# The order of row fetches and scatters in GpSimd's queue, in the expert stage of a graph layer

**Trace summary.** How to read it: one execution, slowest core, us unless ns; L and a number is a source line. 1 busy time by engine, 2 the same in 40 slices (tenths; PEclk the granted TensorE clock), 3 DMA queues, 4 the chain that set the end, 5 groups by cost and what they waited for, 6 DMA issues and landing times. The chain is left out here.

```text
span 2533.5 us, 37522 instructions
## 1 busy us (share of the span) xinstructions
PE 2023.5 (80%) x11060; PEld 1728.4 (68%) x11060; DVE 1808.5 (71%) x3550; ACT 761.6 (30%) x1591; POOL 1324.4 (52%) x1134
## 2 busy tenths in 40 slices
PE   4665477777755788888888888894799999999997
PEld 2544244444445577777777777694699999999997
DVE  9677566667667566666666666648788888888885
ACT  1443000000001111111111111123366666666664
POOL 0000477777767366666666666500355556566663
PEclk9787688999978799999998999957899999999999
DMA  5233255555565333333333333235378787787884
GB/s 180 85 111 118 67 163 156 158 154 153 153 206 179 95 106 115 99 107 110 112 109 111 109 115 106 82 102 172 110 214 217 218 219 215 212 220 217 222 216 89
DMA packets 261057, 374.06 MB, mean 148 GB/s; under 512 B 37864, under 2 KB 214125, under 8 KB 260942
## 3 DMA queue, kind: packets, MB, share of 16 engines
q1 hardware_dynamic: 192084, 222.96, 28.1%
q0 software_dynamic: 64096, 145.69, 22.2%
q10 hardware_dynamic: 4762, 4.06, 0.5%
HBM read 305.54 MB, written 67.05 MB: 147 GB/s over the span
## 5 line engine op out<-in xcount | busy, mean ns | idle before, releaser
L479 POOL DMA_INDIRECT b_arena<-gt_d,b_idx x880 | 898.4, 1021 | 455.8 <-issue 238.7
L710 DVE TENSOR_TENSOR g_acc<-g_acc,b_bank 128x256 f32 x880 | 368.5, 419 | 408.2 <-PE b_bank L1126 296.5
L1126 PE MATMUL b_bank<-b_arena,b_hot 128*128 128x256 f32 x1760 | 472.2, 412 | 143.3 <-DVE g_acc L710 128.2
L1126 PEld LDWEIGHTS b_bank<-b_arena,b_hot 128*128 128x128 f32 x1760 | 349.0, 204 | 232.5 <-issue 96.8
L1620 POOL DMA_INDIRECT out<-b_yw,r_slot_row x112 | 206.7, 1846 | 277.2 <-DVE b_yw L1746 260.1
L1654 PE MATMUL b_bank<-b_part 128*128 128x256 f32 x2688 | 334.2, 284 | 3.7 <-DVE b_part L1750 3.7
L1654 PEld LDWEIGHTS b_bank<-b_part 128*128 128x128 f32 x2688 | 329.2, 193 | 4.0 <-issue 4.0
L1707 ACT ACTIVATE b_hT<-b_bank,w_vec 128x256 f32<-128x256 f32 x448 | 225.1, 502 | 205.6 <-PE b_bank L1654 204.3
L1668 PE MATMUL b_bank<-b_w_hi,b_part 128*128 128x256 f32 x896 | 257.9, 288 | 0.0
L1668 PE MATMUL b_bank<-b_w_lo,b_part 128*128 128x256 f32 x896 | 253.4, 283 | 0.0
L1668 PE MATMUL b_bank<-b_w_hi,b_h_lo 128*128 128x256 f32 x896 | 253.3, 283 | 0.0
(11 more groups left out here) (299 smaller groups left out, 2948.5 us busy)
## 6 DMA issues: line engine op xcount, KB each, us to landing
w_E<-in_ffn_W SPq DMA_DIRECT2D x112, 1024.0 KB, 6.8
b_arena<-gt_d,b_idx POOLq DMA_INDIRECT x880, 2.8
w_b2e<-in_ffn_b SPq DMA_DIRECT2D x56, 128.0 KB, 3.3
g_acc<-in_x SPq DMA_DIRECT2D x7, 896.0 KB, 16.4
xn_d<-b_groups SPq DMA_DIRECT2D x49, 128.0 KB, 1.8
xT_d<-b_groups SPq DMA_DIRECT2D x49, 128.0 KB, 1.8
gt_d<-g_acc SPq DMA_DIRECT2D x49, 128.0 KB, 1.8
b_groups<-xT_d SPq DMA_DIRECT2D x49, 128.0 KB, 3.5
```

Source lines behind the costliest of these rows:

```text
L479: pool.indirect_dma_start(out=rows[:, i % RING], out_offset=None, in_=gt_d, in_offset=bass.IndirectOffsetOnAxis(ap=idx_s[:, i:i + 1], axis ...
L710: v.tensor_tensor(tile, tile, item_bank(i), ALU.add).then_inc(added, 1)
L1126: pe.matmul(item_bank(i), hot[:, i // UNIT % 2, i % UNIT], rows[:, i % RING], start=True, stop=True).then_inc(summed, 1)
```

**Timings so far.**

- median of 3 runs: 2539.24 us (2538.15 to 2543.28)
- the profiled execution's own time: 2535.34 us
- its span in the trace: 2533.5 us
- busy: TensorE, VectorE, ScalarE, GpSimd: 80%, 71%, 30%, 52%
- fetches (L1611): 108 timed, 1.88 us each on GpSimd
- scatters (L1620): 112 timed, 1.85 us each on GpSimd

**Computes.**

```python
def _L0_ffn_ref(x, Wr, br, ln_g, ln_b, W1, b1, W2, b2):
    B, S, D = x.shape                       # 1, 6250, 256
    ...
    probs = jax.nn.softmax(xt @ Wr + br, axis=-1)
    top_p, top_idx = jax.lax.top_k(probs, 2)
    weights = top_p / top_p.sum(axis=-1, keepdims=True)
    ...                                     # xn: xt, normalized
    xe = xn[None, :, :] * ln_g[:, None, :] + ln_b[:, None, :]
    h = jax.nn.gelu(jnp.einsum('end,edh->enh', xe, W1) + b1[:, None, :], approximate=False)   # 1024 wide
    y = jnp.einsum('enh,ehd->end', h, W2) + b2[:, None, :]
    y_tok = jnp.transpose(y, (1, 0, 2))
    sel = jnp.take_along_axis(y_tok, top_idx[:, :, None], axis=1)
    out = (weights[:, :, None] * sel).sum(axis=1)
x = x + _L0_ffn_ref(_layernorm(x, axis=-1)[None], ...)[0]
```

**Patch.** For each tile t, the two fetches for tile t+3 are put in front of the two scatters of tile t. All waits, buffers and instructions stay the same. The first fetches, ahead of the loop, stay those of tile 2 (tiles 0 and 1 are fetched before the stage).

```diff
                 for n in range(2):
                     fetch(2, n)
                 for t in range(ETILES):
                     for n in range(2):
+                        fetch(t + 3, n)
+                    for n in range(2):
                         send(t, n)
-                    for n in range(2):
-                        fetch(t + 3, n)
                 pool.wait_ge(y_sent, 32 * ETILES)
```

**Outcome.** The kernel now needs 1.6% less time.

The changed kernel takes 2502.88 us (median of 4 runs, 2494.98 to 2508.33) against 2541.06 us before (4 runs, 2538.15 to 2543.28). The ratio is 0.9841, with a 95% interval of 0.982 to 0.9862. The medians stand 38 us apart, and the ratio comes to 40 us of 2541. Forecast were 29 us less, and 37 at most (2539 to 2502).

What follows compares the result with a forecast made beforehand. The prediction took TensorE to pace the expert stage, idle for late rows: some 54 turns at 0.56 us give 30 us, less 1 us for VectorE, so 2539 - 29 = 2510 us, range 2502 to 2527.

Steps and rivals of the forecast that it cites:

- TensorE paces the stage, and it lacks one wait: Expert stage: TensorE busy 94.87 us of 100, lacking nearly only the transposes' wait for fetched rows, 28.6 us over 51 tiles.
- The chain of waits behind the idle time: Expert stage: transposes, second scatter, two fetches, 8.41 us of transfer, transposes again; two tiles go round in about 25.6 us.
- The fetches get a whole tile of lead: GpSimd's queue: fetches still issue at about 2122.8, but their rows are needed a whole tile, some 12.7 us, later.
- Nothing new turns up, and VectorE has hardly any room: Expert stage: nothing is added and the wait goes; VectorE has about 11 us of work a tile.
- The 1 us that was taken off for VectorE: Expert stage: 1 us less gain because VectorE has hardly any room, leaving 29 us.
- The fear on the other side: Expert stage: wait returns for VectorE's splits or weight loads, scatter-to-landing costs a little; about 2546 us; slower, chance 0.03.
- 54 turns at 0.56 us a tile: Transposes at the head of each expert-stage turn: removing their idle wait for fetched rows gives 30 us.
- The tile without waits: Expert stage: a tile with rows already there takes 12.12 us, between two first scatters, against 12.7 in the mean.

**Why the time fell by more than was forecast.**

**The cause.** TensorE waited in front of its transposes for rows whose fetch was issued too late, behind two scatters that wait for the previous result. With the fetches in front of the scatters these waits, 30.8 us in 39 places as the profile counts them, fall to none, and the time from one tile to the next falls from 12.70 to 11.97 us: 40.0 us over 55 tiles, which is the measured 40 us of the ratio 0.9841 (38 between the medians). Holding the fetches back by 2.34 us on GpSimd, with a fill of an unused tile in front of them, cost 46 us in the old order and nothing in the new one. A kernel in the new order whose fetches also wait for the weighed output, as the scatters do, so that they gain no tile of lead, took 2499.3 us, the whole gain.

What "too late" means stands in the timeline of the kernel before, here the rows of ScalarE, VectorE and GpSimd after the transposes at 2107.18:

```profile
2108.01 1.02 ACT L1697 ACTIVATE b_xeT<-b_bank,w_vec 128x256 f32<-128x256 f32 x2 [1.16 <-PE b_bank L1641]
2108.93 1.91 ACT L1715 ACTIVATE b_w_hi<-w_E 128x2048 fp32r<-128x2048 f32 x1
2110.96 2.29 DVE L1750 TENSOR_TENSOR b_w_lo<-w_E,b_w_hi 128x2048 fp32r<-128x2048 f32 x1 [0.74 <-ACT b_w_hi L1715]
2111.42 3.09 POOL L1611 DMA_INDIRECT r_xs<-z_d,r_slot_row  x1 [0.30 <-issue]
2113.17 1.22 DVE L1753 CAST b_part<-w_E 128x2048 fp32r<-128x2048 f32 x1
```

The second fetch of a tile falls into VectorE's subtraction and cast, and ends at 2114.51, 0.12 us after the cast. So it is in 44 of 54 tiles: the fetch starts 4.23 to 4.96 us after the transposes before it, and wherever in that stretch it starts, it ends 0.12 us after the cast, 7.27 to 7.35 us after those transposes. In front of the rows' transposes TensorE then stands idle in 40 of the 44, for 0.07 to 1.59 us. In eight other tiles the fetch starts 2.46 to 3.70 us after the transposes and takes 0.98 us, and TensorE is never idle for its rows. The rows of the first fetch had landed 4.0 us before they were needed, in the median of the 44. VectorE's cast follows the transposes through ScalarE's work, so this is a loop of one tile: at 2107.18 the transposes, 7.33 us to the end of the fetch, 5.32 us until its rows have landed, 0.12 us, the next transposes at 2119.95, 12.77 us in sum. The change takes the rows out of it: the fetch is still drawn out (2.36 us at 2114.12 in the kernel after), but its rows have a tile's time left. In the kernels where fetches and scatters alternate, or where the fetches stand in front but wait for the weighed output, the fetch is through before the subtraction starts. No run took VectorE's cast away, so that without it the old order would be as fast is not shown.

**TensorE paces the stage, and it lacks one wait.** Right. After the change TensorE is busy all of 100 us, and its chain of waits holds nothing but its own matmuls.

**The chain of waits behind the idle time.** The forecast took it from transposes over the second scatter and two fetches through 8.41 us of transfer to transposes, two tiles in 25.6 us. That the fetches stand too late behind the scatters is right. The rest is misread: the chain goes from one tile's transposes to the next one's, 12.77 us, the program has no wait of the second scatter on the transposes (its gap of 0.30 us is the same after the change, where the profile puts it down to no wait), and 3.09 of the 8.41 us are GpSimd still at work on the fetch until VectorE's cast is over. The forecast's time was worked out from the idle time and not from this chain, so the misreading did not move it.

**The fetches get a whole tile of lead.** Right as a description, since the fetches behind the scatters of t are now those of t+4, and 2.34 us more of delay there did no harm. But it was not what the gain needed: fetches that start some 4.3 us sooner, ahead of the two scatters' time on GpSimd, were enough, and with one fetch of a tile put in front of the scatters and the other left behind them, which starts some 1.3 us sooner, a tile already took 12.01 us.

**Nothing new turns up, and VectorE has hardly any room.** Nothing did. VectorE went from 86.66 to 91.97 us of 100 and DMA from 0.79 to 0.85, and neither makes TensorE wait. The 1 us that was taken off for VectorE was not lost. The fear on the other side, that full resources would bring the wait back, had no share in the result. The scatters were as fast as before: 5.7 us to landing in the median from 1850 to 2440 us, against 5.5.

**The size: the term that failed.** The forecast took 54 turns at 0.56 us a tile, the idle time that the profile puts in front of the transposes, or 30 us, as all that late rows cost. This term was too small. The true cost of late rows was 12.70 - 11.97 = 0.73 us a tile, 40 us for 55 tiles. Two things were left out. First, idle time is counted from the modelled end of the matmul before. Where nothing waits, the next one starts well before that end, as in TensorE's timeline of the kernel after:

```profile
2108.22 1.12 PE L1654 MATMUL b_bank<-b_part 128*128 128x256 f32 x8
2109.18 0.60 PE L1641 MATMUL b_bank<-g_ident,r_xs 128*128 128x128 f32 x4
2109.54 0.36 PE L1668 MATMUL b_bank<-b_w_hi,b_part 128*128 128x256 f32 x1
```

The transposes start at 2109.18, 0.16 us ahead of the end 2109.34 of the matmuls before. So each wait costs 0.16 us more than its idle time says: 39 x 0.16 = 6.2 us, and shorter waits show no idle time at all. Second, after a wait the pipeline fills anew. In TensorE's timeline of the kernel before, one such wait:

```profile
2118.23 1.12 PE L1654 MATMUL b_bank<-b_part 128*128 128x256 f32 x8
2119.95 0.65 PE L1641 MATMUL b_bank<-g_ident,r_xs 128*128 128x128 f32 x4 [0.60 <-DMA r_xs<-z_d,r_slot_row]
2120.36 0.36 PE L1668 MATMUL b_bank<-b_w_hi,b_part 128*128 128x256 f32 x1
```

From the transposes to the first product are 0.41 us instead of 0.36, 2 us over 39 waits. The row says 0.60 us of idle time; from the eight matmuls to the first product it is 2.13 us here and 1.32 us in the kernel after, 0.81 us more. Idle time of 30.8 us, 6.2 and 2 make 39 us of the 40.

The Trainium skill warns in "Perfetto Trace Analysis", under "Identifying the Most-Contended Engine", that matmul busy time is a bad measure of how close TensorE is to its limit, because pipelined instructions look smaller in the trace. The trace agrees in a small way: TensorE was busy 94.87 us of 100 before, 5% idle, and it had 0.73 of 12.70 us, 6%, to give, and counting its matmuls says it better (785 in 100 us against 839).

**The tile without waits was read from the wrong pair.** Two scatters 12.12 us apart were taken for a tile whose rows were there in time, which seemed to confirm 0.56 us. The real figure is 11.94 us, from one transposition to the next in the kernel after. The pair before still held a short wait that the idle time does not show: the transposes beside it stand 12.14 us apart (2374.34 to 2386.48) with no idle time in front of the later ones.

**What to carry to other kernels.**

On an engine that issues transfers in order, put those whose condition is met early in front of those that wait for the newest result, and check each loop that the order closes: putting both fetches between the two scatters made the next tile's first scatter, and the fetches behind it, wait for the landing of the second, and gained nothing. Little lead is needed: fetches that started 1.3 to 4.3 us sooner brought the gain. Look at when a late transfer's row on GpSimd ends, beside VectorE's timeline, and not only at when it starts: here a fetch that started 3.70 us after the transposes ended at 4.7, and one that started at 4.23 ended only at 7.3. And measure a stall of TensorE from start to start against a tile without it, not by its idle time, which is short by the overlap of two matmuls.

**What the runs showed of the hardware.**

A fill by GpSimd held a copy of VectorE up. With a fill of 128x2000 between scatters and fetches in the old order, VectorE's cast of the 128x512 `xeT` took 1661 ns in the mean instead of 465. VectorE's timeline of that kernel, and then GpSimd's:

```profile
2136.45 2.81 DVE L1757 CAST b_part<-b_xeT 128x512 fp32r<-128x512 f32 x1 [0.71 <-ACT b_xeT L1701]
```

```profile
2136.63 2.34 POOL L1631 MEMSET b_idle_t<- 128x2000 f32 x1
```

The cast ended at 2139.26, just after the fill's end at 2138.97. In the new order the same fill met no such cast (425 ns). The Trainium skill, "SBUF — State Buffer", "SBUF: two separate sides", says that VectorE and GpSimd share a pair of ports that the one that starts first holds for a whole instruction while the other is blocked. The trace agrees that one is blocked while the other works; by its rows the cast starts 0.18 us ahead of the fill, so that the first to start wins is not seen here.

What an indirect transfer costs on GpSimd depends on what VectorE does beside it: the same fetch took 0.98 to 1.01 us or 2.3 to 3.1 us of GpSimd's time. From 1850 to 2440 us, every fetch that was under way when VectorE's cast of 128x2048 (fp32r from f32) began ended 0.12 us after that cast: 40 in the kernel before, 50 after, 46 with both fetches between the scatters. The second scatter, which has this place in the kernel whose fetches wait for the weighed output, ended 0.31 us after the cast, 50 times. And a fetch that started inside VectorE's subtraction behind the cast (128x2048 from 128x2048) ended 0.85 to 0.87 us after that subtraction, 43 times with both fetches between the scatters. These rows of GpSimd and VectorE, from the kernel with both fetches between the scatters, show the two cases:

```profile
2122.96 2.50 POOL L1611 DMA_INDIRECT r_xs<-z_d,r_slot_row  x1 [0.30 <-issue]
2124.12 1.22 DVE L1753 CAST b_part<-w_E 128x2048 fp32r<-128x2048 f32 x1
2125.37 2.29 DVE L1750 TENSOR_TENSOR b_part<-w_E,b_part 128x2048 fp32r<-128x2048 f32 x1
2125.77 2.76 POOL L1611 DMA_INDIRECT r_xs<-z_d,r_slot_row  x1 [0.31 <-issue]
```

And the fetches' median from issue to landing rose from 6.3 to 7.0 us while the kernel became faster: what counted was when they were issued, not how fast they ran.
